# Slot scores taken from the raw slots, and the second attention's Wv·Wo product made once on the chip and used on split tokens

**Profiler page.** One profiled execution on the slowest core, in us unless ns is written; L12 is line 12 of the kernel. 1 busy time (PEld: TensorE's weight loads), 2 busy tenths in 40 slices (PEclk: granted clock), 3 DMA queues, 4 the chain that ended last, 5 costly groups with the idle time before them and its releaser, 6 DMA issues.

```text
span 311.4 us, 5827 instructions; the slowest of 8 cores (307.0 to 311.4 us)
## 1 busy us (share of the span) xinstructions
PE 281.0 (90%) x1938; PEld 220.9 (71%) x1938; DVE 237.9 (76%) x930; ACT 194.4 (62%) x652; POOL 87.4 (28%) x120
## 2 busy tenths in 40 slices
PE   0699998899898988999999999999999998877994
PEld 0465454466896977899999997986799876545441
DVE  3865857867877777999745996975357698999985
ACT  1159998478889897586652115345779583654543
POOL 0455302465211011158342100201113123002344
PEclk9999999799999999999999999999999999999999
DMA  6993000000000000000000000000000000000001
GB/s 130 271 354 113 0 0 2 0 1 4 0 2 0 1 3 0 2 1 2 0 2 0 3 0 3 0 2 0 0 3 0 3 0 2 1 0 2 1 17 51
DMA packets 3941, 7.61 MB, mean 24 GB/s; under 512 B 447, under 2 KB 2555, under 8 KB 3784
## 3 DMA queue, kind: packets, MB, share of 16 engines
q1 hardware_dynamic: 3480, 6.15, 6.5%
q10 hardware_dynamic: 432, 1.10, 1.5%
HBM read 6.72 MB, written 0.52 MB: 23 GB/s over the span
## 4 chain that ended last, share of the span: by engine, by line
PE 66%; DVE 17%; ACT 9%; DMA 3%; issue 2%; POOL 2%; SPq 0%; DVEq 0%
PE PM L627 9%; PE PM L667 5%; PE PM L655 4%; PE PM L589 4%; PE PM L590 4%; PE PM L591 4%; PE PM L687 4%; PE PM L562 4%; DMA m_h<-in_x_dram 3%; PE PM L559 3%; PE PM L822 2%; PE PM L448 2%; ACT b_p L889 2%; PE PM L679 2%; DVE xn L1310 2%
## 5 line engine op out<-in xcount | busy, mean ns | idle before, releaser
L627 PE MATMUL PM<-wdn,m_h 128*128 128x128 f32 x256 | 31.1, 275 | 0.0
L627 PEld LDWEIGHTS PM<-wdn,m_h 128*128 128x128 f32 x256 | 30.0, 192 | 0.5 <-issue 0.5
L1030 ACT ACTIVATE b_p<-PM,b_nm 128x128 f32<-128x128 f32 x64 | 22.7, 379 | 12.2 <-DVE b_nm L1506 12.1
L1004 ACT ACTIVATE m_h<-PM 128x512 f32<-128x512 f32 x32 | 18.9, 597 | 9.6 <-PE PM L591 8.4
L1479 DVE SCALAR_TENSOR_TENSOR xc<-PM,m_w,xc 128x128 f32<-128x128 f32 x56 | 19.1, 346 | 6.0 <-PE PM L627 4.8
L1209 POOL TENSOR_TENSOR m_h<-m_h 128x512 f32<-128x512 f32 x16 | 17.8, 1124 | 16.4 <-ACT m_h L1004 16.4
L562 PEld LDWEIGHTS PM<-m_h 77*128 77x128 f32 x144 | 20.5, 191 | 1.4
L1219 POOL TENSOR_TENSOR b_p<-b_p,b_rs 128x512 f32<-128x512 f32 x8 | 8.3, 1040 | 47.0 <-DVE b_rs L1515 47.0
L562 PE MATMUL PM<-m_h 77*128 77x128 f32 x144 | 21.5, 276 | 0.0
L889 ACT ACTIVATE b_p<-PM,a_nm 128x128 f32<-128x128 f32 x64 | 18.8, 482 | 4.0 <-DVE a_nm L1346 4.0
L1506 DVE TENSOR_REDUCE b_nm<-PM 128x4 f32<-128x512 f32 x16 | 11.0, 689 | 11.1 <-PE PM L667 11.1
(11 more groups left out here) (295 smaller groups left out, 875.3 us busy)
## 6 DMA issues: line engine op xcount, KB each, us to landing
staging<-in_L_ffn_w_up_dram SPq DMA_DIRECT2D x2, 512.0 KB
wdn<-in_L_ffn_w_down_dram SPq DMA_DIRECT2D x1, 1024.0 KB
m_h<-in_x_dram SPq DMA_DIRECT2D x4, 128.0 KB, 9.4
staging<-in_L_attn_Wq_dram SPq DMA_DIRECT2D x1, 512.0 KB
wo<-in_L_attn_Wo_dram SPq DMA_DIRECT2D x1, 512.0 KB
fw<-in_L_ffn_expert_w_dram SPq DMA_DIRECT2D x1, 512.0 KB
out_dram<-xc SPq DMA_DIRECT2D x4, 128.0 KB, 1.7
b_p<-in_fused_dram ACTq DMA_DIRECT2D x1, 448.0 KB, 7.9
```

What stands on the lines that cost most here:

```text
L627: last = mm(ch.PB[:, f, (e % 4) * 128:(e % 4) * 128 + 128], ch.m_h[:, 2 * e + k, b * T:b * T + T], wdn[:, 2 * e + k, :], start=(k == 0), s ...
L1004: f(ch.m_hj[:, j, :], ch.PB[:, j % 2, :], ACT.Relu).then_inc(B["relu_r"].sem, 1)
L1030: last = f(ch.b_p[:, j, :], ch.PB[:, h, i * T:i * T + T], ACT.Exp, bias=ch.b_nm[:, j:j + 1], accum_out=ch.b_sum[:, j:j + 1])
```

**Old kernel.**

- time, median of 3 runs: 314.57 us (314.53 to 315.36)
- span of the profiled execution, slowest core (core 3): 311.4 us
- spans of the eight cores: 307.0 to 311.4 us
- PE busy: 281.0 us, 90% of the span
- DVE busy: 237.9 us, 76%
- ACT busy: 194.4 us, 62%
- POOL busy: 87.4 us, 28%

**Task.**

```python
# layer 0, slot attention: three rounds, the slots are the 128 tokens
k_proj = rmsnorm(P, input_norm_w) @ Wk.T          # P: 77 context rows
v_proj = rmsnorm(P, input_norm_w) @ Wv.T
for _ in range(3):
    sn = slots * rsqrt(mean(slots**2) + 1e-6) * slot_norm_w
    scores = (sn @ Wq.T) @ k_proj.T * D**-0.5
    attn = softmax(scores, axis=-2)               # over the slots
    attn = attn / (sum(attn, axis=-1) + 1e-6)
    slots = gru_cell(attn @ v_proj, slots, ...)
# layer 1, self-attention with 8 heads of 128 and one shared key and value
q = x @ Wq + bq                                   # 8 heads
k, v = split(x @ Wkv + bkv)                       # one head
probs = softmax(causal((q + pe) @ (k + pe).T * scale))
x = x + concat_heads(probs @ v) @ Wo
```

**Change tried.** In the slot rounds, `hT` is now multiplied with `kq` directly (two matmuls whose result has the slots on the partitions and 77 columns), the norm's factor of each row is applied when ScalarE evicts that result, and it is transposed to give the scores. The product waits for the new slots only, not for the norm. In the second attention the products Wv·Wo[head] (128x1024) and bv·sum(Wo) are made once, in chain a's context stage: one transpose, one f32 matmul of 128 columns and two of 512, evictions that split the result into `wvo_h` and `wvo_l`, and a reduction of Wo over its heads on DVE. Each chain then makes `vw1` from its split tokens with three F32R matmuls of 512 columns in place of one f32 matmul; the v projection (three F32R matmuls), its eviction, and the split of Wv fall away, and GpSimd adds the bias product to the residual (one 128x256 addition a chain). The router's gate takes two f32 matmuls instead of three F32R ones, and the causal mask is kept once and broadcast. The four order lists are written anew.

```diff
@@ -105,29 +105,30 @@
 
 ORDER = {
     "pe": (
...
     ),
     "act": (
...
     ),
     "pool": (
...
     ),
     "dve": (
...
     ),
 }
 
...
@@ -351,11 +353,12 @@
         fused_psum = chains[-1].PM
         stage = [ch.staging for ch in chains]
         wup, wq1, wkv1 = (stage[0][:, 0:1024], stage[1][:, 0:1024]), stage[2][:, 0:1024], stage[3][:, 0:256]
+        wos, wvT = stage[1][:, 1024:1152], stage[1][:, 1152:1280]
+        bvo, pes = stage[2][:, 1024:1152], stage[2][:, 1152:1280]
         sel_in = stage[3][0:MC, 256:256 + JX]
         cmask = stage[0][:, 1024:1152]
         SPLIT = ((wup_h[:, 0:1024], wup_l[:, 0:1024], wup[0], 1.0), (wup_h[:, 1024:2048], wup_l[:, 1024:2048], wup[1], 1.0),
-                 (wq1_h[:], wq1_l[:], wq1, 1.0), (wkv1_h[:, 0:128], wkv1_l[:, 0:128], wkv1[:, 0:128], D ** -0.5),
-                 (wkv1_h[:, 128:256], wkv1_l[:, 128:256], wkv1[:, 128:256], 1.0), (mgate_h[:], mgate_l[:], mgate, 1.0))
+                 (wq1_h[:], wq1_l[:], wq1, 1.0), (wk1_h[:], wk1_l[:], wkv1[:, 0:128], D ** -0.5))
 
         early_loaded, fused_loaded, late_loaded = sem("early_loaded"), sem("fused_loaded"), sem("late_loaded")
 
...
@@ -520,17 +524,24 @@
                     yield
                     if t == 0:
 
+                        pe.wait_ge(*A["kq_r"].at(1))
+                        pe.wait_ge(*A["xnT_r"].at(3))
                         pe.wait_ge(*C["vbd_r"].at(len(VT)))
+                        if ch is chains[0]:
+                            pe.wait_ge(wvo_lo, 2)
+                    else:
+                        pe.wait_ge(*S["h_r"].at(u))
+                    for b in range(GB):
+                        last = mm(ch.PS[:, 1, b * MC:b * MC + MC], ch.hT[:, b * T:b * T + T], ch.kq[:, b, :], start=True, stop=True)
+                    last.then_inc(S["qk_ps"].sem, 1)
+                    if t > 0:
+                        for b in range(GB):
+                            last = tp(ch.PS[:, 0, b * T:b * T + T], ch.hT[:, b * T:b * T + T], ident)
+                        last.then_inc(S["hp_ps"].sem, 1)
+                    yield
                     pe.wait_ge(*S["sn_r"].at(u + 1))
                     for b in range(GB):
-                        last = tp(ch.PS[:, 1, b * T:b * T + T], ch.sn[:, b, :], ident)
-                    last.then_inc(S["snT_ps"].sem, 1)
-                    yield
-                    if t == 0:
-                        pe.wait_ge(*A["kq_r"].at(1))
-                    pe.wait_ge(*S["snT_r"].at(u + 1))
-                    for b in range(GB):
-                        last = mm(ch.PS[0:MC, 0, b * T:b * T + T], ch.kq[:, b, :], ch.snT[:, b, :], start=True, stop=True)
+                        last = tp(ch.PS[0:MC, 0, b * T:b * T + T], ch.s_qk[:, b, :], ident)
                     last.then_inc(S["sc_ps"].sem, 1)
                     yield
                     pe.wait_ge(*S["at_r"].at(u + 1))
...
@@ -542,8 +553,6 @@
                     for b in range(GB):
                         last = tp(ch.PS[0:MC, 0, b * T:b * T + T], ch.s_an[:, b, :], ident)
                     last.then_inc(S["anT_ps"].sem, 1)
-                    if t == 0:
-                        pe.wait_ge(*A["xnT_r"].at(3))
 
                     mm(ch.PS[:, 1, 0:GT], whh[:, 256:384], ch.hT[:], start=True, stop=True).then_inc(S["g_ps"].sem, 1)
                     yield
...
@@ -562,16 +571,16 @@
                             last = mm(ch.PS[:, bank, b * T:b * T + T], ch.vw[:, b, 128 * k:128 * k + 128], ch.s_anT[:, b, :],
                                       start=(k == 2), stop=True, skip_group_check=True)
                         last.then_inc(S["g_ps"].sem, 1)
-                    yield
-                    pe.wait_ge(*S["h_r"].at(u + 1))
-                    for b in range(GB):
-                        last = tp(ch.PS[:, 0, b * T:b * T + T], ch.hT[:, b * T:b * T + T], ident)
-                    last.then_inc(S["hp_ps"].sem, 1)
 
 
                 def thread_s():
                     for t in range(3):
                         yield from s_round(t)
+                    yield
+                    pe.wait_ge(*S["h_r"].at(3))
+                    for b in range(GB):
+                        last = tp(ch.PS[:, 0, b * T:b * T + T], ch.hT[:, b * T:b * T + T], ident)
+                    last.then_inc(S["hp_ps"].sem, 1)
 
 
                 def b_norm_T(u):
...
@@ -596,7 +605,8 @@
                 def b_moe_up():
                     yield from b_norm_T(0)
                     for b in range(GB):
-                        last = mm3(ch.PB[:, 1, b * NE:b * NE + NE], (ch.b_xh[:, b, :], ch.b_xl[:, b, :]), (mgate_h[:], mgate_l[:]))
+                        mm(ch.PB[:, 1, b * NE:b * NE + NE], ch.b_xh[:, b, :].bitcast(F32), mgate, start=True, stop=False)
+                        last = mm(ch.PB[:, 1, b * NE:b * NE + NE], ch.b_xl[:, b, :].bitcast(F32), mgate, start=False, stop=True)
                     last.then_inc(B["mg_ps"].sem, 1)
                     for j in range(NJ):
                         yield
...
@@ -632,15 +642,12 @@
 
                 def b_qkv():
                     yield from b_norm_T(1)
-                    mm3(ch.PB[:, 0, 0:GT], (wkv1_h[:, 0:128], wkv1_l[:, 0:128]), b_x).then_inc(B["k_ps"].sem, 1)
-                    mm3(ch.PB[:, 1, 0:GT], (wkv1_h[:, 128:256], wkv1_l[:, 128:256]), b_x).then_inc(B["v_ps"].sem, 1)
+                    mm3(ch.PB[:, 1, 0:GT], (wk1_h[:], wk1_l[:]), b_x).then_inc(B["k_ps"].sem, 1)
                     for h in range(H1):
                         yield
-                        if h == 0:
+                        if h == 1:
                             pe.wait_ge(*B["k_r"].at(1))
-                        elif h == 1:
-                            pe.wait_ge(*B["v_r"].at(1))
-                        else:
+                        elif h >= 2:
                             pe.wait_ge(*B["q_r"].at(h - 1))
                         hs = slice(128 * h, 128 * h + 128)
                         mm3(ch.PB[:, h % 2, 0:GT], (wq1_h[:, hs], wq1_l[:, hs]), b_x).then_inc(B["q_ps"].sem, 1)
...
@@ -649,11 +656,12 @@
                         for f in range(2):
                             yield
                             if b == 0:
+                                pe.wait_ge(wvo_lo, 2)
                                 pe.wait_ge(*B["q_r"].at(H1 - 1 + f))
                             else:
                                 pe.wait_ge(*B["vw_r"].at(2 * b - 1 + f))
-                            mm(ch.PB[:, f, :], ch.v1T[:, b, :], wo1[:, 4 * f:4 * f + 4, :].rearrange("p h d -> p (h d)"),
-                               start=True, stop=True).then_inc(B["vw_ps"].sem, 1)
+                            mm3(ch.PB[:, f, :], (ch.b_xh[:, b, :], ch.b_xl[:, b, :]),
+                                (wvo_h[:, f, :], wvo_l[:, f, :])).then_inc(B["vw_ps"].sem, 1)
 
 
                 def b_scores(b, f):
...
@@ -662,7 +670,7 @@
                         pe.wait_ge(*B["vw_r"].at(2 * GB - 1 + f))
                     else:
                         pe.wait_ge(*B["x4_r"].at(2 * b - 1 + f))
-                    mm(ch.PB[:, f, :], ident16[:], cmask16[:].rearrange("p h t -> p (h t)"), start=True, stop=False, skip_group_check=True)
+                    mm(ch.PB[:, f, :], ident16[:], cmask16[:].unsqueeze(1).to_broadcast([128, 4, 128]), start=True, stop=False, skip_group_check=True)
                     for h in range(4 * f, 4 * f + 4):
                         last = mm(ch.PB[:, f, (h % 4) * T:(h % 4) * T + T], ch.q1[:, h, b * T:b * T + T], ch.k1[:, b, :],
                                   start=False, stop=True, skip_group_check=True)
...
@@ -725,7 +733,7 @@
                     yield
                     pe.wait_ge(late_loaded, N_LATE)
                     pe.wait_ge(hi_made, len(SPLIT) + 1)
-                    pe.wait_ge(lo_made, len(SPLIT))
+                    pe.wait_ge(lo_made, len(SPLIT) + 1)
                     pe.wait_ge(ch.ctx_loaded, 32)
                     pe.wait_ge(*A["vw_r"].at(GB))
                     mm(ch.PX[:, 0, 0:GM], ywk, ch.cT[:].rearrange("p b m -> p (b m)"), start=True,
...
@@ -741,9 +749,16 @@
                             tp(ch.PX[0:w, 1, i * D:i * D + D], maskT[:, j:j + w], ident)
                         mm(ch.PX[:, 1, 2 * D:3 * D], vcol[:, V_XBV:V_XBV + 1].to_broadcast([128, 128]), ywo, start=True,
                            stop=True).then_inc(mask_psum, 1)
+                        yield
+                        pe.wait_ge(*C["xk_r"].at(1))
+                        tp(ch.PX[:, 0, 0:D], wkv1[:, 128:256], ident)
+                        mm(ch.PX[:, 0, D:2 * D], vcol[:, V_BV1:V_BV1 + 1].to_broadcast([128, 128]), wos, start=True,
+                           stop=True).then_inc(wv_psum, 1)
                     for i, (j, w) in enumerate(VT):
                         yield
                         if i == 0:
+                            if ch is chains[0]:
+                                pe.wait_ge(wv_ready, 2)
                             pe.wait_ge(*C["xk_r"].at(1))
```

(110 more changed lines are left out.)

**Predicted.** TensorE's issue was taken to bound the kernel from 16 to about 260 us, VectorE the last stretch. Terms 1.4 + 2 + 1.5 + 1.5 - 2.6, about 4 us less, gave 310.5 us, range 306.5 to 315.5.

**Outcome.** Change in run time: +0.82%.

| | before | after |
|---|---|---|
| median of 9 runs each | 314.57 us | 318.45 us (315.02 to 320.35) |
| ratio after / before | | 1.0082, 95% interval 1.0047 to 1.0118 |
| spans of the eight cores, profiled execution | 307.0 to 311.4 us | 309.2 to 318.6 us |
| mean granted clock of a core | 0.988 to 0.999 | 0.961 to 0.983 |

The kernel became slower by 0.8%, where 1.3% faster was forecast. The ratio compares the means of the fast runs alone and leaves out two of the nine after the change, 320.18 us and the profiled 320.35 us, whose clocks were like those of the other seven. In all nine executions after the change the mean granted clock of every core lay between 0.960 and 0.990.

A forecast was written before the change was run, and what follows sets the result against it.

The forecast's parts named there:

- a matmul removed in the busy stretch is time removed: From 16 to about 260 us TensorE's issue was taken as the bound, so each removed matmul saves its time.
- Its way to the other side: New lists put product, evictions and wait before slot rounds; chain a stalls, last stretch staggers worse: 317 us; slower 0.18.
- the shorter slot round trip ends waits: Slot rounds: two ScalarE steps and a transpose less behind the norm end waits of 1.5 and 0.7 us; 1.5 taken.
- slot scores of 77 columns instead of 128: Slot scores: 48 records stream 77 columns instead of 128, at most 2 us saved; 1.5 us taken.
- The value products with split tokens: Line 655: 16 f32 products of 0.78 us each become three F32R matmuls, 0.72 us; other bound 3.8 us, 2 taken.
- The v projection: Second attention: 12 F32R records removed at 0.12 us each, saving 1.4 us.
- The gate: Router's gate: 8 more small records, adding 0.5 us.
- The one-time product: Wv·Wo made once, adding about 2.1 us of TensorE.
- The order of the lists: New lists put the product, its evictions and its wait ahead of the slot rounds; part of the 317 us slower case.

**Why the prediction was wrong.**

The main cause: in the new order TensorE's granted clock falls from 2.4 to 1.2 GHz in more cores and for longer, among stretches in which TensorE stands idle waiting (holes). After the change a core spent 13.6 us of its span at half clock in the mean, against 2.6 us before. Of the 13.6 us, 3.4 us lie before 70 us of the span, where a single hole of 1.5 us was followed by the fall in six of eight cores; 1.7 us lie near 140 us, in four cores, behind a hole of 1.7 us; and 8.5 us lie from 275 us on, in all eight cores, among several holes of 0.4 to 1.2 us. With twelve holes of the changed kernel filled by useless matmuls, 39 more and nothing removed, no core fell to half clock before 300 us of the span, and the time was 311.56 us against 318.45. The holes were no shorter for being filled, so what came back is the clock and not the holes' own length. Filling the late five alone gave 314.85 us and left the late half clock in one core of eight; filling the early seven alone gave 314.36 us. In ratios to the kernel before: 1.0082 as changed and 0.9896 with the holes filled, so the clock costs it 0.0186 of the time before, 5.9 us; a core that never stood idle would lose half of those 13.6 us, 6.8 us. The kernel before, with its holes filled in the same way, went to 0.9929, so the clock costs it 2.2 us. What is left for the new work and lists at full clock is 1.0 us in their favour: 5.85 - 2.23 - 1.04 = 2.58 us, the 0.8% that was measured (the terms are differences of the same four ratios, so that they add up is no further proof). That the new work and lists are ahead at full clock isn't certain, as the intervals of the two filled kernels overlap (0.9835 to 0.9958 and 0.9894 to 0.9964).

**That a matmul removed in the busy stretch is time removed.** The prediction priced each removed matmul as time saved, and this is the step that failed. It holds only if the holes and the clock stay as they are, and the clock's part of the loss grew by 3.6 us (5.85 - 2.23), more than the 1.1 us of work that went away. The forecast took TensorE's time as work divided by a fixed rate and had no term for the clock, although the mean clocks of the cores were 0.988 to 0.999 before, not 1. Nor was TensorE as full from 16 us on as in the two stretches from 140 to 220 us that it was judged by: from 60 to 100 us it was busy 36.80 of 40 us on core 4. Its way to the other side put the loss on stalls of chain a and a worse stagger of the last stretch, at 317 us; the time was near, the mechanism only in part. Longer single waits were there, but their own length was not the loss, since filling them with work left them as long (1.99 us from record to record across the longest on core 5, filled or not) and gave 5.9 us back.

**That the shorter slot round trip ends waits, 1.5 us.** The waits ended, and more than was counted: 5.0 us of TensorE's waits in the slot stage of one core became 0.5 us. As much waiting stood elsewhere. TensorE's idle time over the whole span was 29.8 us before and 29.5 us after on that core; seven waits of 0.6 to 1.0 us in the slot stage were given for five of 1.0 to 1.7 us outside it. The sum of idle time was the same, in fewer and longer pieces. No half clock followed the slot stage's holes in any core before the change.

**That slot scores of 77 columns instead of 128 save 1.5 us.** Next to nothing was saved. Records of one line, in order of time, core 5 before and after (start, us, line, shape, count):

```profile
98.90 0.60 PE L533 MATMUL PM<-m_h 128*77 128x128 f32 x4
99.34 0.60 PE L559 MATMUL PM<-m_h,gru 128*128 128x256 f32 x2
```

```profile
95.85 0.57 PE L535 MATMUL PM<-m_h 128*128 128x77 f32 x4
96.26 0.38 PE L539 MATMUL PM<-early,m_h 128*128 128x128 f32 x2
```

Four records held the engine 0.44 us before and 0.41 us after. The shape says why: the 77 went from the stationary operand to the moving one, and the stationary one became 128 wide. The page TensorE: Matmul & The Clock Gate, of the Trainium skill, in its section on LDWEIGHTS, gives a weight load's time by the columns of the stationary operand; the 0.10 us a record here, with 77 moving columns, agrees with a record that is set by its load. So do the gate's records, which have 8 moving columns and 128 stationary ones and take 0.11 us each. No run changed the shape alone.

**The value products with split tokens save 2 us.** About right, and a little better: 2.7 us. The start of one product and of what follows it, core 5 before and after:

```profile
185.83 1.02 PE L655 MATMUL PM<-wo,xn 128*128 128x512 f32 x2
186.69 1.05 PE L627 MATMUL PM<-wdn,m_h 128*128 128x128 f32 x8
```

```profile
191.10 0.40 PE L598 MATMUL PM<-wvo_h,b_xh 128*128 128x512 f32 x1
191.34 0.39 PE L599 MATMUL PM<-wvo_h,b_xl 128*128 128x512 f32 x1
191.56 0.39 PE L600 MATMUL PM<-wvo_l,b_xh 128*128 128x512 f32 x1
191.79 0.28 PE L598 MATMUL PM<-b_xh,wq_h 128*128 128x256 f32 x1
```

One full f32 product held TensorE 0.86 us, the three split ones 0.69 us: 0.17 us, 16 times, is 2.7 us. Busy time would have told the opposite, since the three records' durations of 0.39 to 0.40 us overlap.

**The rest of the sum.** The v projection saves 12 records at 0.12 us, 1.4 us, as forecast. The gate costs 8 records more at 0.11 us, 0.9 us, not 0.5. The one-time product costs 2.1 us, as forecast (four records at 0.43 us, and some 0.4 us for the transpose of Wv and the bias product). TensorE's work is then 1.4 + 2.7 - 0.9 - 2.1 = 1.1 us less, where the same terms of the forecast, with the 1.5 us for the slot scores, came to 2.3 us and the whole sum, with the waits, to about 4. It is near the 1.0 us between the two kernels with filled holes, whose sign the runs don't show.

**The order of the lists** was taken as a risk to a gain in the work. It is not separable from the work: with the new work in the old order, its new steps placed by hand, the kernel took 329.09 us, and on one core TensorE was busy 32.12 us of 40 from 60 to 100 us where it had been busy 36.80 of 40.

**What to carry to other kernels.**

Where TensorE sets the pace, its idle time is not to be judged by the sum alone, but with the granted clock read beside it, core by core: here the idle time of a core stayed at 29.8 and 29.5 us, while the time at half clock went from 2.6 to 13.6 us and cost more than the work that was saved. A cheap test is to fill the holes with matmuls whose result nobody reads; if the kernel gets faster with more work and the granted clock rises, the clock was the loss. Work should be priced by the start-to-start spacing of records at full clock: four records with 77 moving columns took 0.41 us here, and four with 128 took 0.44 us.

**What the runs showed of the hardware that was not expected.**

- A hole of 1.6 us isn't always followed by the half clock. On core 5 after the change the one of 1.5 us at 44.5 us was, those of 1.7 us at 137.6 and of 1.6 us at 174.3 us were not; on four other cores the one of 1.7 us was, and in no core the one near 174 us. The program is the same on all cores, so the length of a hole alone doesn't decide it.
- The late half clock also hangs on what came before: it was in eight of eight cores after the change, in six with the first two holes filled, and in two with seven early holes filled, though the last of those seven lies at 174 us. Before the change it was in two of eight cores, though core 5 then had as little work from 257 to 275 us (busy 14.92 of 18 us, against 15.07 after). So filling the late holes takes the fall away, but what brings it on after the change isn't settled by these runs.
- It strikes cores one by one. The slowest core sets the kernel's time, and it was the one with most of it: 318.6 us of span at a mean clock of 0.961, beside 309.2 us at 0.983 on the fastest.
